# Fill of a transformer layer: direct rows for tile 0, part of the weight splitting behind the last chunk

## The chip, the cores and the metric

One core of one Trainium2 chip runs the whole kernel in one launch. The metric is the device time of an execution in microseconds. A profiled execution gives the traces shown here.

## The reference, cut to what matters

The input x (64 batches, 64 rows, 64 modes, complex) gives a token matrix h of 64 x 64 tokens by 1024 columns. A layer of attention and a layer of routed low-rank experts follow.

```python
h = tok_ref(A_abslog, A_phase, x, 1024)          # 2 * Re(sum_n C_n (A-1)/log A * A^t), t < 1024
qkv = layernorm(h) @ Wqkv                        # 32 query heads of 32, one shared key and value head
scores = q k^T * 32**-0.5 + alibi, causal; probs = softmax(scores)
h = h + (probs @ v) @ Wo
q = layernorm(h) @ Wq_w.T; scores = q @ keys.T   # 64 experts, the best 16, softmax over them
z = layernorm(h) @ A_w.T, gated by expert
h = h + z_gated @ B_w.T * 2
```

All is float32. The kernel keeps that accuracy on TensorE by splitting each operand into a high and a low float16 part, scaled by a power of two for the weights, and by three products (high by high, high by low, low by high).

## The kernel before, in words

**Phase 1, the chunks.** h is made in 16 chunks of 4 rows (for all 64 batches). For each chunk VectorE makes four products (`r_product`, L1078, and `d_product`, L1082), GpSimd two sums (L925, L927), TensorE the turned input (L490) and the contraction (L500), and ScalarE copies the result out of PSUM into `krow` (L741). SP stores it to `h_rows` in DRAM (`store_k`, L370). Before the chunks, VectorE computes phases in sixteen small dependent steps (L979 to L1006), three multiplications `unit` by `times` (L1010) and a rounding, while GpSimd multiplies out the exponent table (L903).

**Weights.** They come in beside the chunks. A weight's scale needs its sum of magnitudes (`weight_sum`, L725, ScalarE), a spread over the partitions on TensorE (`spread_bound`, L479) and a few dependent steps on VectorE (`weight_scale`, L1027 to L1032). The high part is then a scaled copy on ScalarE, and the low part a scaled difference on VectorE. For Wqkv these stand in the chunks: ScalarE's L753 behind chunks 1 to 8, VectorE's L1110 behind chunks 4 to 11. Wo takes the place of Wqkv in `stage`, piece by piece (L380, behind the low part of the same piece), and ScalarE sums piece k behind chunk k + 7. Behind the last chunk A_w and B_w are turned by TensorE in sixteen steps (`prepare`, L533), with the high part on ScalarE (L763) and the low part on VectorE (L1126), and Wo is split in four quarters (`split_wo`, ScalarE L769, VectorE L1160).

**Phase 2, the tiles.** 32 tiles of 128 tokens pass through a pipeline that is written out by hand for each engine: step i holds attention of tile i, the projection of tile i - 1, the experts of tile i - 2, and the normalisation of tile i + 1. Each engine takes its instructions in the order of the program, SP its DMAs too, and waits only on semaphores. A tile is loaded from `h_rows` (L388); its statistics (L1146, L1149) go to GpSimd for the reciprocal root (L945 to L956); it is normalised (L1153), split into high rows (ScalarE, L789) and low rows (VectorE, L1184), turned by a DMA transposition (L421) and multiplied by Wqkv: keys and values (L551), the first half of the queries, the turned keys (L639), the second half (L569). Then follow scores (L587), mask and maximum (L1281, L1290), exponentials (ScalarE, L870), attention (L604) and the projection by Wo (L551). `stay_busy` (L562) puts 14 filler matmuls ahead of tiles 0 and 1.

## Time and profile before

| what | us |
|---|---|
| median of 3 runs | 1350.7 |
| lowest and highest | 1348.41, 1351.93 |
| the profiled execution's own time | 1350.07 |
| its span in the profile | 1348.3 |
| TensorE busy in the span | 1278.7 |
| VectorE busy | 1001.4 |
| ScalarE busy | 742.3 |
| GpSimd busy | 219.7 |

The time of an execution is a little over its span; what is read from the trace lies within the span and is counted from its start. The chunks end at about 132 us, the steady loop of tiles begins at about 220.

### The profile page before, as it was taken

The page shows a single profiled execution, that of the slowest core. Times are in us where ns is not written, and L with a number is a line of the kernel's source. Part 1 is how long each engine was busy: PE and PEld are TensorE (multiplying, and loading weights), DVE is VectorE, ACT ScalarE, POOL GpSimd, SP SyncE. Part 2 cuts the span into 40 slices and gives each one's busy share as a digit, 9 for nine tenths or more (in the row PEclk, how much of TensorE's full clock was granted, in tenths as well). Part 3 has the DMA queues.
Part 4 walks back from the last instruction along what each step waited for, and adds up shares of the span by engine and source line. Part 5 has one row for each costly group of instructions (what it writes and reads, how often), then busy time and mean ns, then how long its engine had stood idle before and what let it go on. Part 6 is the DMA issues. An engine that isn't in the chain of part 4 may idle for free.

```text
span 1348.3 us, 39804 instructions
## 1 busy us (share of the span) xinstructions
PE 1278.7 (95%) x15572; PEld 861.7 (64%) x15572; DVE 1001.4 (74%) x1716; ACT 742.3 (55%) x2820; POOL 219.7 (16%) x437
## 2 busy tenths in 40 slices
PE   2788779999999999999999999999999999999998
PEld 2566566666666666666666666666666666666643
DVE  7997777777777777777777777777777777777653
ACT  5666665555555555555555555555555555555430
POOL 2797111111111011001111111111101101111010
PEclk9999899999999999999999999999999999999999
DMA  7489435655565455555555555565555555545432
GB/s 278 117 255 273 105 80 96 119 119 119 118 119 116 107 91 116 102 104 99 105 111 119 119 119 119 118 119 119 116 89 115 97 108 100 104 106 115 103 87 63
DMA packets 330427, 161.24 MB, mean 120 GB/s; under 512 B 302992, under 2 KB 305168, under 8 KB 330272
## 3 DMA queue, kind: packets, MB, share of 16 engines
q1 hardware_dynamic: 329312, 157.26, 53.7%
q8 instruction: 139, 2.28, 0.7%
q10 hardware_dynamic: 960, 1.57, 0.3%
q14 instruction: 16, 0.13, 0.0%
HBM read 49.75 MB, written 33.55 MB: 62 GB/s over the span
## 4 chain that ended last, share of the span: by engine, by line
PE 84%; DVE 6%; ACT 4%; DMA 2%; POOL 2%; issue 1%; ACTq 0%; SPq 0%; DVEq 0%; POOLq 0%
PE ps L551 50%; PE ps L569 23%; PE ps L604 3%; PE ps L587 3%; PE ps L500 2%; ACT arena L870 2%; POOL arena L927 1%; DVE arena L1078 1%; POOL arena L925 1%; DMA stage<-stage 1%; DMA h_rows<-arena 1%; DMA arena<-arena 0%; PE ps L562 0%; PE ps L490 0%; DVE wb_s L1126 0%
## 5 line engine op out<-in xcount | busy, mean ns | idle before, releaser
L870 ACT ACTIVATE arena<-arena 128x64 f32<-128x64 f32 x1024 | 339.9, 333 | 45.6 <-DVE arena L1290 45.6
L569 PE MATMUL ps<-arena,wqkv_s 128*128 128x128 f16 x6144 | 352.1, 219 | 0.0
L569 PEld LDWEIGHTS ps<-arena,wqkv_s 128*128 128x128 f16 x6144 | 346.5, 98 | 0.4
L551 PE MATMUL ps<-wo_s,arena 128*128 128x512 f16 x1536 | 338.4, 380 | 3.5 <-issue 1.9
L551 PEld LDWEIGHTS ps<-wo_s,arena 128*128 128x128 f16 x1536 | 150.0, 98 | 187.3 <-issue 8.1
L945 POOL TENSOR_SCALAR arena<-arena 128x1 f32<-128x1 f32 x64 | 38.4, 599 | 1015.7 <-DVE arena L1243 826.9
L870 ACT ACTIVATION_READ_ACCUMULATOR arena<-arena 128x1 f32 x1024 | 191.7, 187 | 0.0
L780 ACT ACTIVATE arena<-ps 128x512 f16<-128x512 f32 x128 | 76.4, 597 | 191.7 <-PE ps L569 175.5
L551 PE MATMUL ps<-wa_s,arena 128*128 128x512 f16 x768 | 176.2, 379 | 0.0
L551 PE MATMUL ps<-wb_s,arena 128*128 128x512 f16 x768 | 171.0, 379 | 2.3 <-DMA arena<-arena 2.3
L1139 DVE TENSOR_TENSOR arena<-ps,arena 128x512 f16<-128x512 f32 x128 | 85.3, 686 | 96.7 <-ACT arena L780 96.6
L551 PEld LDWEIGHTS ps<-wb_s,arena 128*128 128x128 f16 x768 | 75.1, 98 | 93.4 <-DMA arena<-arena 3.3
L551 PEld LDWEIGHTS ps<-wa_s,arena 128*128 128x128 f16 x768 | 70.5, 98 | 82.0 <-issue 6.0
L825 ACT ACTIVATE arena<-arena 128x1024 f16<-128x1024 f32 x32 | 33.8, 1057 | 144.8 <-DVE arena L1153 144.8
L1153 DVE TENSOR_SCALAR arena<-arena 128x1024 f32<-128x1024 f32 x64 | 51.8, 809 | 61.1 <-POOL arena L956 61.1
L861 ACT ACTIVATE stage<-arena 128x1024 f16<-128x1024 f32 x64 | 67.1, 1049 | 48.9 <-DVE arena L1329 48.9
L1281 DVE SCALAR_TENSOR_TENSOR arena<-ps,consts,arena 128x512 f32<-128x512 f32 x128 | 89.3, 739 | 0.0
L1336 DVE TENSOR_TENSOR stage<-arena,stage 128x1024 f16<-128x1024 f32 x64 | 76.7, 1199 | 5.9 <-ACT stage L861 3.1
L1329 DVE TENSOR_TENSOR arena<-arena 128x1024 f32<-128x1024 f32 x64 | 78.4, 1225 | 2.2
L1290 DVE TENSOR_REDUCE arena<-arena 128x16 f32<-128x1024 f32 x64 | 78.1, 1220 | 2.2
L500 PE MATMUL ps<-arena 128*128 128x256 f32 x256 | 65.5, 404 | 15.0 <-POOL arena L927 7.3
L500 PEld LDWEIGHTS ps<-arena 128*128 128x128 f32 x256 | 47.7, 196 | 28.6 <-issue 8.9
(161 smaller groups left out, 1418.8 us busy)
## 6 DMA issues: line engine op xcount, KB each, us to landing
arena<-h_rows SPq DMA_DIRECT2D x64, 512.0 KB, 4.4
h_rows<-arena SPq DMA_DIRECT2D x32, 512.0 KB, 5.7
out_rows<-arena SPq DMA_DIRECT2D x32, 512.0 KB, 3.1
stage<-in_L_attn_Wqkv SPq DMA_DIRECT2D x1, 4352.0 KB, 13.4
stage<-in_L_attn_Wo SPq DMA_DIRECT2D x8, 512.0 KB, 7.7
wb_s<-in_L_ffn_A_w SPq DMA_DIRECT2D x1, 2048.0 KB, 18.0
wo_s<-in_L_ffn_B_w SPq DMA_DIRECT2D x1, 2048.0 KB, 22.9
arena<-in_x ACTq DMA_DIRECT2D x12, 128.0 KB, 4.6
```

The lines of the kernel that those rows point to most:

```text
L500: mm = pe.matmul(k_bank[h % 2][:, q * RW_:(q + 1) * RW_], d_full[b][:, h * DW_ + q * P:h * DW_ + (q + 1) * P], r_full[b][:, h * RW_:(h + 1 ...
L551: mm = pe.matmul(dst, xt[:, s, k, :], w[:, ws, k, cols], start=(k == 0 and n == 0), stop=(k == ktiles - 1 and n == 2))
L569: mm = pe.matmul(bank[BANK_OF[user]][:, (m % 4) * P:(m % 4 + 1) * P], wqkv_s[:, ws, k, m * P:(m + 1) * P], x1T[:, s, k, :], start=(k == 0 ...
L780: act.activation(dst, bank[BANK_OF[user]], cp).then_inc(done, 1)
L861: act.activation(p_rows[:, p, 0, :], probs[:, p * HP:(p + 1) * HP], cp).then_inc(probs_hi, 1)
L870: ins = act.activation(v, v, ACT.Exp, bias=nmax[:, h:h + 1], accum_out=ssum[:, h:h + 1])
L1139: dve.tensor_tensor(t[:, 1, k0:k0 + nk, :].rearrange("p k t -> p (k t)"), bank[BANK_OF[user]], t[:, 0, k0:k0 + nk, :].rearrange("p k t -> ...
L1153: dve.tensor_scalar(dst, src, mv[:, l, 0:1], rs[:, l, 5:6], ALU.subtract, ALU.mult).then_inc(done, 1)
L1281: dve.scalar_tensor_tensor(probs[:, cols], bank[f"sc{n}"], c_score, alibi[:, cols], ALU.mult, ALU.add).then_inc(free[f"sc{n}"], 1)
L1290: dve.tensor_reduce(nmax[:, hh], p3[:, hh, :], AX, ALU.max, negate=True).then_inc(max_ready, 1)
L1329: dve.tensor_tensor(p3[:, hh, :], p3[:, hh, :], srec[:, hh].unsqueeze(2).broadcast_to([P, 16, SEQ]), ALU.mult).then_inc(probs_ready, 1)
L1336: dve.tensor_tensor(p_rows[:, n, 1, :], probs[:, n * HP:(n + 1) * HP], p_rows[:, n, 0, :], ALU.subtract).then_inc(probs_lo, 1)
```

## The change

It does these things:

- **Direct rows.** Tile 0 is gathered in `x0`, an unused low part of `wo_s`. The first 56 rows of its two batches come from `h_rows`, as soon as chunk 13 is stored. The last 8 rows of each come from `krow` by four small copies behind each of chunks 14 and 15 (`first_rows`). TensorE turns the normalised rows (two groups of four transposes), ScalarE takes the high half from PSUM into `x1T`, and VectorE the low half. The DMA transposition of tile 0, its high and low rows and its 14 filler matmuls are gone.
- **Wqkv and Wo.** Low parts 4 to 7 of Wqkv move from the loop of chunks 8 to 11 to behind chunk 15. With them go the loads of pieces 4 to 7 of Wo (behind the last store) and their sums (on ScalarE, behind the first eight prepares). The scale of Wo is computed in step 0, and its quarters are split in the order 2, 3, 0, 1 in steps 0 and 1. The scales of A_w and B_w come ahead of the last contraction.
- **Prepares.** The sixteen stand in four places: eight behind the last contraction, four behind the transposes of tile 0, and four between the query tiles of tile 0.
- **GpSimd.** Its exponent table waits for VectorE's sixteen small steps. The small tiles of the normalisation move out of the arena, and the zeroed blocks wait for the last contraction only.
- **Order of step 0.** In VectorE's step 0 the normalisation of tile 1 comes behind the low keys, the statistics and a quarter of Wo, and its low rows behind the first maximum.

Core of the diff:

```diff
+            def first_rows(n, b):
+
+                wait(sp, krow_ready, HC * (n + 1))
+                src = krow[b].rearrange("p (h w) -> p h w", h=HC)
+                for c in range(2):
+                    for l in range(2):
+                        at = c * SEQ + n * HC
+                        sp.dma_start(x0[at:at + HC, l * HALF:(l + 1) * HALF],
+                                     src[l * BATCH + c:l * BATCH + c + 1, :, :]).then_inc(x0_in, 16)
...
+            first_rows(early, 0)
+            wait(sp, k_stored[1], 32 * early // 2)
+            for c in range(2):
+                sp.dma_start(x0[c * SEQ:c * SEQ + early * HC, :],
+                             h_dram[c * SEQ:c * SEQ + early * HC, :]).then_inc(x0_in, 16)
+            first_rows(CHUNKS - 1, 1)
             store_k(CHUNKS - 1, 1)
+            for k in range(KT // 2, KT):
+                load_wo(k)
+            wait(sp, x0_in, 16 * 10)
             phase1_over(sp)
...
-            load(h_in, 0, h_loaded)
...
-            for n in range(len(PREPS)):
+            for n in range(KT):
                 prepare(n)
-            pe.wait_ge(prep_free, len(PREPS))
+            pe.wait_ge(krow_ready, SEQ)
+            pe.wait_ge(xn1_ready, 1)
+            for half in range(2):
+                for k in range(4):
+                    mm = pe.transpose(bank[f"wide{1 + half}"][:, k * P:(k + 1) * P],
+                                      xn1[:, (4 * half + k) * P:(4 * half + k + 1) * P], eye)
+                mm.then_inc(x0_columns, 1)
+            for n in range(KT, KT + 4):
+                prepare(n)
...
                         if m == 3:
                             fill("q_0", i, mm)
+                        if isinstance(i, int) and i == 0:
+                            if m == 1:
+                                spread_bound(OW, bank["wide0"][:, 0:P])
+                            prepare(KT + 4 + m)
...
+            spare = [z_rows, zT.rearrange("p s k t -> p (s k t)")] + [
+                attT[:, half, :, :].rearrange("p k t -> p (k t)") for half in range(2)]
+            for k in range(KT // 2, KT):
+                wo_sum(k, spare[k - KT // 2])
+            for half in range(2):
+                act.wait_ge(x0_columns, half + 1)
+                act.activation(x1T[:, 0, 4 * half:4 * half + 4, :].rearrange("p k t -> p (k t)"),
+                               bank[f"wide{1 + half}"], cp).then_inc(x0_hi, 1)
+            for n in range(KT, KT + 4):
+                prepare(n)
...
-            pool.wait_ge(poles_copied, 2)
+            pool.wait_ge(dve_steps, PHASE_STEPS)
...
-            with dve.Fori(2, 2 + KT // 2) as j:
+            with dve.Fori(2, 2 + KT // 4) as j:
                 for b in range(2):
                     chunk(2 * j + b, b)
                     wait(dve, wqkv_hi, 2 * j + b - 3)
+                    low_wqkv(bass.ds(2 * j + b - 4, 1))
+            with dve.Fori(2 + KT // 4, CHUNKS // 2) as j:
                 for b in range(2):
                     chunk(2 * j + b, b)
+            dve.wait_ge(wqkv_hi, KT)
+            for k in range(KT // 2, KT // 2 + 2):
+                low_wqkv(slice(k, k + 1))
+            weight_scale(AW, BW, bank["sc3"][:, 0:2 * P])
+            for k in range(KT // 2 + 2, KT):
+                low_wqkv(slice(k, k + 1))
```

How the instructions stand, word for word, in three places. First VectorE behind its last chunk, before:

```order
L1117 TENSOR_REDUCE scales<-wo_sums 128x1 [waits wsum]
L1027 TENSOR_REDUCE scales<-ps 128x3 [waits wmax_spread]
L1028 TENSOR_SCALAR scales<-scales 128x3 [waits dve_steps]
L1029 TENSOR_SCALAR scales<-scales 128x3 [waits dve_steps]
L1030 RECIPROCAL scales<-scales 128x3 [waits dve_steps]
L1031 TENSOR_SCALAR scales<-scales 128x3 [waits dve_steps]
L1032 TENSOR_SCALAR scales<-scales 128x3 [waits dve_steps]
```

and now (L1172 is a low part of Wqkv):

```order
L1172 SCALAR_TENSOR_TENSOR wqkv_s<-stage,scales,wqkv_s 128x1088 [waits wqkv_hi]
L1172 SCALAR_TENSOR_TENSOR wqkv_s<-stage,scales,wqkv_s 128x1088
L1092 TENSOR_REDUCE scales<-ps 128x2 [waits wmax_spread]
L1093 TENSOR_SCALAR scales<-scales 128x2 [waits dve_steps]
L1094 TENSOR_SCALAR scales<-scales 128x2 [waits dve_steps]
L1095 RECIPROCAL scales<-scales 128x2 [waits dve_steps]
L1096 TENSOR_SCALAR scales<-scales 128x2 [waits dve_steps]
L1097 TENSOR_SCALAR scales<-scales 128x2 [waits dve_steps]
L1172 SCALAR_TENSOR_TENSOR wqkv_s<-stage,scales,wqkv_s 128x1088 [waits wscale]
L1172 SCALAR_TENSOR_TENSOR wqkv_s<-stage,scales,wqkv_s 128x1088
```

Two low parts stand ahead of the scales and two behind them, and the scale of Wo is no longer among them.

Second, ScalarE behind its last copy of the chunks, now (L773 sums a piece of Wo, L834 is the high half of tile 0, L815 the high part of a prepare):

```order
L815 ACTIVATE wa_s<-ps,scales 128x512 [waits prep_full,wscale]
L815 ACTIVATE wa_s<-ps,scales 128x512 [waits prep_full] x7
L773 ACTIVATE arena,wo_sums<-stage 128x1024 [waits wo_in2]
L773 ACTIVATE arena,wo_sums<-stage 128x1024 [waits wo_in3]
L773 ACTIVATE arena,wo_sums<-stage 128x1024 [waits wo_in0]
L773 ACTIVATE arena,wo_sums<-stage 128x1024 [waits wo_in1]
L834 ACTIVATE arena<-ps 128x512 [waits x0_columns] x2
L815 ACTIVATE wb_s<-ps,scales 128x512 [waits prep_full] x4
L858 ACTIVATE arena<-ps 128x128 [waits small_full]
```

The four sums stood between the copies of chunks 11 to 15; now they stand ahead of the high half of tile 0.

Third, VectorE in step 0, from the last prepare to the low rows of tile 1, now (L1206 low queries, L1238 low keys, L1213 statistics, L1227 a quarter of Wo, L1369 and L1378 mask and maximum, L1251 low rows):

```order
L1206 TENSOR_TENSOR arena<-ps,arena 128x512 [waits q_hi,dve_steps]
L1238 TENSOR_TENSOR arena<-ps,arena 32x2x64 [waits keys_hi]
L1238 TENSOR_TENSOR arena<-ps,arena 32x2x64 x3
L1246 TENSOR_TENSOR arena<-arena 128x128 [waits v_hi]
L1213 BN_STATS norms<-arena 128x6 [waits h_loaded]
L1213 BN_STATS norms<-arena 128x6
L1216 BN_AGGR norms<-norms 128x2 [waits stats1]
L1227 SCALAR_TENSOR_TENSOR wo_s<-stage,scales,wo_s 128x2048 [waits wo_hi]
L1206 TENSOR_TENSOR arena<-ps,arena 128x512 [waits q_hi]
L1220 TENSOR_SCALAR arena<-arena,norms 128x1024 [waits rstd_steps1]
L1369 SCALAR_TENSOR_TENSOR arena<-ps,consts,arena 128x512 [waits sc0_full,alibi_in]
L1369 SCALAR_TENSOR_TENSOR arena<-ps,consts,arena 128x512 [waits sc1_full]
```

The maximum (L1378) and the low rows (L1251) follow. Before, the statistics, two quarters of Wo and the normalisation stood ahead of the low queries, and the low rows ahead of the second low queries.

## Rows read from the trace of the kernel before

**Rows 1.** The page, part 1: busy us, share of span, instructions.

```profile
PE 1278.7 (95%) x15572; PEld 861.7 (64%) x15572; DVE 1001.4 (74%) x1716; ACT 742.3 (55%) x2820; POOL 219.7 (16%) x437
```

**Rows 2.** Timeline of TensorE: start us, us, engine, line, operation, count, idle before.

```profile
128.16 3.88 PE L500 MATMUL ps<-arena 128*128 128x256 f32 x16 [0.91 <-POOL arena L927]
...
153.63 6.06 PE L562 MATMUL ps<-wqkv_s 128*128 128x512 f16 x14 [4.19 <-DVE wb_s L1126]
...
159.52 0.86 PE L551 MATMUL ps<-wqkv_s,arena 128*128 128x64 f16 x24
...
165.70 5.52 PE L569 MATMUL ps<-arena,wqkv_s 128*128 128x128 f16 x96
...
173.60 3.19 PE L562 MATMUL ps<-wqkv_s 128*128 128x512 f16 x14
...
178.22 0.87 PE L551 MATMUL ps<-wqkv_s,arena 128*128 128x64 f16 x24 [1.42 <-DMA arena<-arena]
...
199.80 12.21 PE L551 MATMUL ps<-wo_s,arena 128*128 128x512 f16 x48 [1.46 <-issue]
...
219.82 0.30 PE L639 MATMUL ps<-ident,arena 128*128 128x128 f32 x1 [1.75 <-ACT arena L804]
```

**Rows 3.** Timelines of GpSimd and VectorE, the first 27 us.

```profile
4.96 4.07 POOL L903 TENSOR_TENSOR arena<-arena 128x2304 f32<-128x2304 f32 x1 [4.11 <-DVE arena L987]
...
5.14 3.94 DVE L980 TENSOR_SCALAR arena<-arena 128x64 f32<-128x64 f32 x1
...
23.76 0.32 POOL L914 TENSOR_TENSOR arena<-arena 128x64 f32<-128x64 f32 x1
...
24.43 1.25 POOL L916 TENSOR_TENSOR arena<-arena 128x64 f32<-128x64 f32 x1
...
25.42 1.61 DVE L1055 TENSOR_TENSOR arena<-arena 128x1280 f32<-128x1280 f32 x1
```

**Rows 4.** Timelines of VectorE and GpSimd in the chunks.

```profile
91.15 1.41 DVE L1110 SCALAR_TENSOR_TENSOR wqkv_s<-stage,scales,wqkv_s  x1
...
91.37 3.43 POOL L927 TENSOR_TENSOR arena<-arena 128x1024 f32<-128x1024 f32 x1
...
109.74 2.36 POOL L927 TENSOR_TENSOR arena<-arena 128x1024 f32<-128x1024 f32 x1
```

**Rows 5.** Timeline of SP's queue: issue start us, us of issuing.

```profile
118.77 2.15 SPq L380 DMA_DIRECT2D stage<-in_L_attn_Wo  x1
...
172.10 1.98 SPq L421 DMA_TRANSPOSE arena<-arena  x1
```

**Rows 6.** The page, part 6: DMA issues, KB each, median us to landing.

```profile
arena<-h_rows SPq DMA_DIRECT2D x64, 512.0 KB, 4.4
...
stage<-in_L_attn_Wo SPq DMA_DIRECT2D x8, 512.0 KB, 7.7
```

**Rows 7.** Timeline of ScalarE.

```profile
127.78 1.05 ACT L725 ACTIVATE wa_s<-stage 128x1024 f16<-128x1024 f32 x1
...
175.26 0.35 ACT L870 ACTIVATE arena<-arena 128x64 f32<-128x64 f32 x1 [2.10 <-DVE arena L1290]
```

**Rows 8.** Timeline of VectorE behind the last chunk.

```profile
134.23 0.17 DVE L1032 TENSOR_SCALAR scales<-scales 128x3 f32<-128x3 f32 x1
...
143.56 1.29 DVE L1146 BATCH_NORM_STATS2 arena<-arena 128x6 f32<-128x512 f32 x2 [1.75 <-DMA arena<-h_rows]
...
166.43 2.35 DVE L1160 SCALAR_TENSOR_TENSOR wo_s<-stage,scales,wo_s 128x2048 f16<-128x2048 f32 x1
...
168.70 0.69 DVE L1139 TENSOR_TENSOR arena<-ps,arena 128x512 f16<-128x512 f32 x1
...
170.72 1.22 DVE L1184 TENSOR_TENSOR arena<-arena 128x1024 f16<-128x1024 f32 x1
...
172.58 1.40 DVE L1281 SCALAR_TENSOR_TENSOR arena<-ps,consts,arena 128x512 f32<-128x512 f32 x2
...
216.92 0.81 DVE L1153 TENSOR_SCALAR arena<-arena 128x1024 f32<-128x1024 f32 x1 [1.96 <-POOL arena L956]
```

**Rows 9.** Busy time by stretch, around the filler matmuls; PEclk is the granted clock.

```profile
155.00:157.50 2.50, 2.50 (x8) 0.85 (x7) 2.50 (x2) 0.77 (x1) 0.00 (x0) 0.50 0.65 205
```

More of the change, by code:

```diff
@@ L1196, in step @@
                     normalise(0, h_in, xn1, i + 1, xn1_ready)
+                    split_wo(3)
                 if on("ffn") and not (isinstance(i, int) and i == LAST):
                     low_x2(i)
+                if isinstance(i, int) and i == -1:
+                    dve.wait_ge(x0_in, 16 * 10)
+                    norm_stats(0, x0, 0)
+                    for n in range(4, KT):
+                        prepare(n)
+                    normalise(0, x0, xn1, 0, xn1_ready)
+                    for half in range(2):
+                        dve.wait_ge(x0_hi, half + 1)
+                        dve.tensor_tensor(x1T[:, 1, 4 * half:4 * half + 4, :].rearrange("p k t -> p (k t)"),
+                                          bank[f"wide{1 + half}"],
+                                          x1T[:, 0, 4 * half:4 * half + 4, :].rearrange("p k t -> p (k t)"),
+                                          ALU.subtract).then_inc(x0_lo, 1)
+                    dve.wait_ge(wsum, OW - 1 + KT)
+                    dve.tensor_reduce(scales[:, OW, 0:1], wo_sums[:, :], AX, ALU.max).then_inc(wmax, 1)
+                    for n in range(KT, KT + 4):
+                        prepare(n)
+                    return
@@ new lines, in step @@
+                if first:
+                    for n in range(KT + 4, len(PREPS)):
+                        prepare(n)
+                    weight_scale(OW, OW, bank["wide0"][:, 0:P])
+                    link(dve.scalar_tensor_tensor(c_score, inv[QW], SOFT_SCALE, inv[QW], ALU.mult, ALU.mult))
+                    link(dve.tensor_tensor(c_proj, inv[QW], inv[OW], ALU.mult))
+                    link(dve.scalar_tensor_tensor(c_ffn, inv[AW], FFN_SCALE, inv[BW], ALU.mult, ALU.mult))
+                    low_keys(i)
+                    low_values(i, odd)
@@ L1199, in step @@
                 if on("next") and not early:
[L1200 removed]
+                    wait(dve, h_loaded, 16 * (i + 1))
                     norm_stats(0, h_in, i + 1)
[L1202 to L1208 removed]
@@ L1209, in step @@
-                if on("attn"):
-                    if not early:
-                        low_keys(i)
-                        low_values(i, odd)
-                if isinstance(i, int) and i == 0:
-                    low_rows(i)
+                if on("attn") and not first and not early:
+                    low_keys(i)
+                    low_values(i, odd)
+                if first:
+                    split_wo(0)
                 elif on("next") and not early:
@@ L1297, in step @@
                     row_max(0)
+                    if first:
+                        low_rows(i)
                 if on("proj") and not last:
@@ L1303, in step @@
                     row_max(1)
+                    if first:
+                        split_wo(1)
                 if on("ffn"):
@@ L1313, in step @@
                     low_rows(i)
-                if isinstance(i, int) and i == -1:
-                    for n in range(KT + 4, len(PREPS)):
-                        prepare(n)
-                    split_wo(0)
-                    split_wo(1)
                 if on("ffn"):
@@ L1348, in step @@
                     scale(0)
+                    if first:
+                        split_wo(2)
                 if on("proj") and not last:
```

159 lines of the change are left out of this document (82 added, 77 removed).

## The prediction

> **What bounds the kernel now.** I read the page first: TensorE is busy for 95% of the span [rows 1], so a tile in the steady loop costs what its matmuls cost, and the change touches none of them there. What can move is the fill, before TensorE runs without a gap. The timeline of TensorE gives its landmarks [rows 2]: the last chunk's contraction starts at 128.16 us, the first product of tile 0 (keys and values) at 159.52, that of tile 1 at 178.22, the first projection at 199.80, and 219.82 is the last time that it waits. All behind that is matmul work of fixed length, so the change is worth what it moves the start of the first projection. The timelines of VectorE, ScalarE, GpSimd and the queue of SP say what sets these landmarks: between 130 and 200 us the chain hops between VectorE and ScalarE (splitting, scaling, softmax of tiles 0 and 1), and TensorE mostly waits for them.
>
> **Start.** GpSimd's exponent table (4.07 us at 4.96) ran beside VectorE's sixteen small steps, and the second of these took 3.94 us where its neighbours take 0.2 [rows 3]. Now GpSimd waits until the sixteen are done, so this stall of 3.7 us goes. What is late next: VectorE's three multiplications that follow read two operands from SBUF, as L1055 does. While such an instruction runs GpSimd stands still, and one that is pending gets in when it ends: L916 began to wait at 24.43, took 1.25 us where L914 of the same size takes 0.32, and ended at 25.68, after L1055 had been issued at 25.42 [rows 3]. So GpSimd takes its 4 us behind the first multiplication and the other two stand still instead. I take +0.1 us; the bounds are +0.3 and -2.7 (3.7 less the 1.0 us that the rounding behind them would wait for GpSimd's end, if they ran beside it). The Trainium skill (SBUF — State Buffer, "Who interferes with whom") says that a VectorE instruction with two SBUF inputs contends with a GpSimd instruction that reads SBUF, and that the later one is blocked for the whole instruction. By that rule the start gains nothing; without it, 2.7 us.
>
> **Chunks 8 to 15.** Four low parts of Wqkv (L1110, 1.41 us) leave the loop. Each held up GpSimd's sum, which takes 3.43 us beside one and 2.36 without [rows 4]. TensorE hardly lived on that: the contraction and the transposes of a chunk fill its time, and before the last contraction it still waited 0.91 us for GpSimd [rows 2]. So some 0.9 us is gained up to the last chunk, not the four times 1.07 that GpSimd gains. But two of the low parts now stand right behind VectorE's last chunk, while GpSimd makes the sum that the last contraction waits for. One gets in ahead of it (+1.1, [rows 4]); were both ahead, +2.2. Net: the last contraction starts at about 128.4, +0.2 (bounds -0.9 and +1.3). The scales of A_w and B_w come from VectorE before it ends and are hidden.
>
> **To the first product.** Before, the rows of tile 0 went to DRAM and back, and the product started 31.4 us behind the last contraction. Now the last four rows of each token go straight to x0 by eight small copies, four behind each of the last two chunks. They, the statistics, GpSimd's six steps and the normalisation give the normalised rows at about 142 (9 to 10 us behind ScalarE's last copy out of PSUM), and TensorE's transposes them turned at 143. What comes last is another wait: ScalarE's queue has the four sums of Wo ahead of the high half of x0. Their loads are issued behind the four small copies and the last store: from 136.3 on, 2.1 us for each issue [rows 5], so the last goes out at 142.5. Behind two stores such a load took 7.7 us to land, and 512 KB of h_rows in the steady loop 4.4 [rows 6]; the last of the four has only its sisters ahead of it, so I take 4.4. The last part of Wo is there at 147 (bounds 145 and 150), its sum (1.05 us and its read-out, [rows 7]) at 148.3, two copies and a subtraction of some 0.65 us later (L1139, [rows 8]) x0 is split, and the product starts at about 150.2: 9.3 us earlier than before. The direct rows have some 4 us in hand, so their own price decides nothing.
>
> **From there to tile 1.** What had been done before the product now lies behind it. Transposes, copies and low parts 12 to 15 stand between the four query tiles of the first half, and a query half is 5.52 us of matmul at full clock [rows 2]. TensorE has had no work from about 145.5 to 150.2. Before, a wait of 4.2 us stood ahead of the 14 filler matmuls, which took 6.06 us at a granted clock of 0.50 (the level of 1.2 GHz, [rows 9]) against 3.19 for the same 14 at full clock [rows 2]. So the first five or six us of this stretch run at the low level too, and cost 2.6 us more. Sum: keys and values 0.9, four query tiles 5.5, four prepares 2.0, the spread 0.3, the clock 2.6: VectorE has the last low part at about 162.4.
> Then, one behind the other on VectorE: scale of Wo and the constants 2.0 (nine dependent steps like L1032); low queries, keys and values 2.1 (168.70 to 170.72 before); statistics of tile 1 1.6 (1.29 and the aggregate); a quarter of Wo 2.35; second low queries 0.7; the reciprocal root on GpSimd, some 2.0, which the quarter of Wo (two SBUF inputs) keeps waiting, so 1.4 beyond these 0.7; normalisation 0.8; scores, mask and first maximum 2.6 (172.58 to 175.26 before); low rows 1.2 [rows 7, 8]. That is 14.7: the low rows of tile 1 end at 177.1, where they ended at 171.9 [rows 8]. The lead of 9.3 us has become a lag of 5. ScalarE's exponentials start about when they did (176 against 175.26).
>
> **To the first projection.** The DMA transposition of tile 1 took 6.1 us from issue to product (172.10 to 178.22, [rows 2, 5]), so the product of tile 1 starts near 183: +4.7. ScalarE waits for its keys, then come the second half of the exponentials, the low probabilities (195.9) and, new in step 1 on VectorE, another quarter of Wo (2.35) ahead of scores, maximum and low attention. The projection starts at 204.0 if the product of tile 1 runs at full clock, and at 206.4 if not, against 199.80. So +4.2 or +6.6, I take +5.3. The projection itself took 12.21 us [rows 2], partly at the low level, and TensorE's waits ahead of it are no shorter now: no difference. Behind it the order is as before.
>
> **Sum.** 0.1 and 0.2 lie within these landmarks; the end moves by +5.3. The profiled execution took 1350.07 us (span 1348.3 and 1.8 around it), 0.6 below the median of 1350.7. Forecast: 1350.07 + 5.3 = **1355.4 us**. What a measurement of this kernel can tell is 0.3%, 4.05 us: faster is below 1346.65, slower above 1354.75.
>
> **Rivals.**
> - *TensorE leads (faster).* The second query half of tile 0 would end at 166.9 against 171.2, 4.2 earlier. If the VectorE work behind it fits into gaps, that lead stays: 1350.07 - 4.2 = 1345.9. For it: VectorE idles several times in this stretch before the change, and mine is a sum of queue places, each of which can be off. Against: the low rows of tile 1 would have to end by 167.7, and the last low part alone is ready at 162.4. It decides if the 14.7 us of VectorE work between them shrink below 5.5, or the last sum of Wo is there by 138. Chance 0.12.
> - *The clock and the loads are kinder.* Wo lands at 145 and the query tiles run at full clock: 2.0 + 2.6 us less, 5.3 - 4.6 = +0.7: 1350.8. For it: the loads of Wo have the queues for themselves for once. Against: the granted clock was low behind a wait of this length [rows 2, 9]. One of the two alone gives 1352.8 to 1353.4. Chance 0.24 for one or both.
> - *The start is not blocked.* VectorE's multiplications with broadcast operands run beside GpSimd: 2.7 less, 1352.7. For it: in the trace no multiplication with two broadcast operands met GpSimd. Against: L916 and L1055 [rows 3], which differ from them in nothing else. Chance 0.10.
> - *The loads are late.* Issues and stores are slower than in my sum and Wo lands at 150, or the last contraction slips by 1.1 more: +8 to +9.5: 1358 to 1359.6. Chance 0.10.
> - *The direct rows do not arrive early.* If they queue behind the store of chunk 14 until 141 or later they take over from Wo, and the change would not do what it says. It would add 1 to 2 us to the forecast and is inside its range.
>
> **How the numbers follow.** My forecast (+3 to +7.5: 1353 to 1357.6) has 0.44. Faster 0.12 from the first rival. Slower: 0.36 of my forecast and 0.10 of the late loads, and 0.05 of the others, 0.51. The rest, 0.37, is within 0.3%. The range leaves out half of the first rival and the end of the late loads: 1346.3 to 1359.5.
>
> **What would show it.** Right: in the profile after, the exponent table of GpSimd is stretched to 5 us or the second of VectorE's multiplications takes over 4; the last contraction starts at 128 to 129; ScalarE is idle until its fourth sum of Wo near 147, and the first product starts 2 us behind; low clock around 152; VectorE's low rows of tile 1 near 177 and the first projection near 205. Wrong: the first product before 147; low rows of tile 1 before 173, where VectorE's work behind the prepares is shorter or earlier than in my sum; a first projection before 200, and with it a faster kernel.

## The result and the profile after

The changed kernel takes 1356.62 us (median of 6 runs, 1354.89 to 1358.49), the kernel before, in the same job, 1350.63. The ratio is **1.0047, with a 95% interval of 1.0037 to 1.0057**: slower by 0.5%. The profiled execution took 1356.25 us with a span of 1354.5, 6.2 more than the span of 1348.3 before.

TensorE's timeline of the kernel after, with the rows that answer to [rows 2] (line 592 was 551, 610 was 569, 603 was 562, 686 was 639):

```profile
127.81 3.85 PE L533 MATMUL ps<-arena 128*128 128x256 f32 x16 [1.95 <-issue]
...
142.63 1.94 PE L576 MATMUL ps<-ident,arena 128*128 128x128 f32 x8 [6.28 <-DVE arena L1220]
144.36 3.42 PE L566 MATMUL ps<-ident,wo_s 128*128 128x128 f32 x16
152.84 1.44 PE L592 MATMUL ps<-wqkv_s,arena 128*128 128x64 f16 x24 [5.06 <-DVE arena L1275]
...
176.44 5.71 PE L603 MATMUL ps<-wqkv_s 128*128 128x512 f16 x14 [2.19 <-ACT arena L850]
183.79 0.87 PE L592 MATMUL ps<-wqkv_s,arena 128*128 128x64 f16 x24 [1.63 <-DMA arena<-arena]
...
204.31 12.76 PE L592 MATMUL ps<-wo_s,arena 128*128 128x512 f16 x48 [2.13 <-DVE arena L1206]
```

The reader is to see a lead turn into a lag. The last contraction starts 0.35 us earlier than before, and the first product 6.7 us earlier. But it stands behind a wait of 5.06 us, and the product of tile 1 and the first projection come 5.6 and 4.5 us later than before. TensorE's next wait, for the keys of tile 2, ends at 224.90 instead of 219.82 [rows 2]: +5.1.

ScalarE's timeline says what the first product waited for:

```profile
145.90 1.06 ACT L773 ACTIVATE arena<-stage 128x1024 f16<-128x1024 f32 x1 [8.82 <-DMA stage<-in_L_attn_Wo]
...
149.74 1.06 ACT L773 ACTIVATE arena<-stage 128x1024 f16<-128x1024 f32 x1 [0.18 <-DMA stage<-in_L_attn_Wo]
...
150.80 1.06 ACT L834 ACTIVATE arena<-ps 128x512 f16<-128x512 f32 x2
```

TensorE had turned the normalised rows by 144.6 (142.63 + 1.94), but the high half of x0 (L834) stands behind four sums of Wo. ScalarE was idle for 8.8 us ahead of the first of them, and the last waited for its load. SP's queue, which issues these loads:

```profile
127.39 5.41 SPq L402 DMA_DIRECT2D wo_s<-arena  x4
132.85 0.89 SPq L410 DMA_DIRECT2D wo_s<-h_rows  x2
133.78 2.45 SPq L402 DMA_DIRECT2D wo_s<-arena  x4
136.28 1.38 SPq L377 DMA_DIRECT2D h_rows<-arena  x2
137.71 5.07 SPq L387 DMA_DIRECT2D stage<-in_L_attn_Wo  x4
```

Taken one by one, the four issues of Wo took 2.01, 2.00, 0.47 and 0.46 us, and the last began at 142.31.

VectorE and GpSimd, from the last low part to the low rows of tile 1, answering to [rows 8]:

```profile
164.12 0.75 DVE L1197 SCALAR_TENSOR_TENSOR wb_s<-ps,scales,wb_s 128x512 f16<-128x512 f32 x1 [1.03 <-ACT wb_s L815]
...
170.22 2.30 DVE L1227 SCALAR_TENSOR_TENSOR wo_s<-stage,scales,wo_s 128x2048 f16<-128x2048 f32 x1
...
174.48 0.81 DVE L1220 TENSOR_SCALAR arena<-arena,norms 128x1024 f32<-128x1024 f32 x1 [1.24 <-POOL norms L1020]
...
177.78 1.21 DVE L1251 TENSOR_TENSOR arena<-arena 128x1024 f16<-128x1024 f32 x1
```

```profile
170.50 2.10 POOL L1009 TENSOR_SCALAR norms<-norms 128x1 f32<-128x1 f32 x1 [29.07 <-DVE norms L1216]
```

GpSimd's first step of the reciprocal root, on one column, takes 2.10 us beside the quarter of Wo on VectorE. For tile 0, with no such neighbour, the same step took 0.22.

Behind 220 us the waits of TensorE are few. The view of waits, first of the kernel before, then of the changed one (us in total, times, longest); the line left out is a wait for VectorE of 1.4 us in both:

```profile
PE ps L551 <- DMA arena<-arena: 2.3, 2, 1.2
PE ps L639 <- ACT arena L804: 1.8, 1, 1.8
...
PE ps L551 <- issue: 0.5, 2, 0.3
PE ps L604 <- DMA stage<-stage: 0.5, 1, 0.5
```

```profile
PE ps L592 <- DMA arena<-arena: 2.7, 3, 1.2
PE ps L686 <- ACT arena L865: 1.8, 1, 1.8
...
PE ps L592 <- issue: 1.1, 4, 0.3
PE ps L645 <- DMA stage<-stage: 0.6, 1, 0.6
```

All five add up to 6.5 and 7.6 us. The difference of 1.1 is the rest of the span: 5.1 + 1.1 = 6.2.

### The profile page after: what moved, and what is told of

Its sections match the earlier page's. It is cut to its first block, busy times and chain, and to the rows that moved or that the text cites. A ratio compares the mean times of both kernels' runs of the same rounds, so it can differ in the third digit from the quotient of the medians.

```text
span 1354.5 us, 39752 instructions
## 1 busy us (share of the span) xinstructions
PE 1276.1 (94%) x15566; PEld 862.6 (64%) x15566; DVE 1004.4 (74%) x1723; ACT 743.1 (55%) x2822; POOL 219.0 (16%) x437
## 4 chain that ended last, share of the span: by engine, by line
PE 82%; DVE 6%; ACT 4%; DMA 2%; SPq 2%; POOL 2%; issue 2%; ACTq 0%; DVEq 0%; POOLq 0%
PE ps L592 50%; PE ps L610 23%; PE ps L628 3%; PE ps L645 3%; PE ps L533 2%; ACT arena L934 1%; DMA arena<-arena 1%; DVE arena L1143 1%; POOL arena L990 1%; POOL arena L992 1%; PE ps L523 1%; SPq L471 1%; SPq L402 1%; DMA stage<-in_L_attn_Wo 1%; DVE arena L1075 0%
## 5 line engine op out<-in xcount | busy, mean ns | idle before, releaser
L1009 POOL TENSOR_SCALAR norms<-norms 128x1 f32<-128x1 f32 x64 | 39.9, 624 | 1029.0 <-DVE norms L1331 829.1
L1206 DVE TENSOR_TENSOR arena<-ps,arena 128x512 f16<-128x512 f32 x128 | 85.2, 685 | 97.8 <-ACT arena L841 97.7
L1220 DVE TENSOR_SCALAR arena<-arena,norms 128x1024 f32<-128x1024 f32 x63 | 51.0, 810 | 62.4 <-POOL norms L1020 62.4
L1369 DVE SCALAR_TENSOR_TENSOR arena<-ps,consts,arena 128x512 f32<-128x512 f32 x128 | 89.3, 739 | 0.0
L1378 DVE TENSOR_REDUCE arena<-arena 128x16 f32<-128x1024 f32 x64 | 78.1, 1220 | 2.2
```

Source lines behind the costliest of these rows:

```text
L1206: dve.tensor_tensor(t[:, 1, k0:k0 + nk, :].rearrange("p k t -> p (k t)"), bank[BANK_OF[user]], t[:, 0, k0:k0 + nk, :].rearrange("p k t -> ...
L1220: dve.tensor_scalar(dst, src, mv[:, l, 0:1], rs[:, l, 5:6], ALU.subtract, ALU.mult).then_inc(done, 1)
L1369: dve.scalar_tensor_tensor(probs[:, cols], bank[f"sc{n}"], c_score, alibi[:, cols], ALU.mult, ALU.add).then_inc(free[f"sc{n}"], 1)
L1378: dve.tensor_reduce(nmax[:, hh], p3[:, hh, :], AX, ALU.max, negate=True).then_inc(max_ready, 1)
```

## The experiments

Each kernel was timed beside the kernel before on the same chip. Single traces differ by up to 1.4 us in when the last contraction starts (127.65 to 129.07), so times are compared by their ratios, and places in the trace by their distance from that contraction where it matters.

**1. The half of Wo back in the chunks, direct rows kept.** The four low parts of Wqkv, the loads and the sums of Wo stand where they stood before the change.

```diff
-            for n in range(6, 6 + KT // 2):
+            for n in range(6, 6 + KT):
                 store_k(n - 1, (n - 1) % 2)
                 load_wo(n - 6)
...
-            for k in range(KT // 2, KT):
-                wo_sum(k, spare[k - KT // 2])
...
-            with dve.Fori(2, 2 + KT // 4) as j:
+            with dve.Fori(2, 2 + KT // 2) as j:
```

> The changed kernel, but the loads, low parts and sums of Wqkv and Wo stay in the chunks as before the change; the direct rows, the places of the prepares and the order of step 0 stay. Theory A (the half of Wo behind the last chunk costs the time: its sums stand ahead of the high half of tile 0): the first product of tile 0 starts near 148 instead of 152.8, right behind the prepares and at full clock, VectorE's last low part of a prepare ends near 158 instead of 164.9, and the time is some 6 us below the changed kernel, 1350 to 1351. Rival B (the prepares between the query tiles and the late scale of Wo cost it, the sums are hidden by them): the first product comes earlier, but the low rows of tile 1 end after 177 and the time stays within 2 us of the changed kernel, 1355 or more.

Measured: 1349.58 us, ratio to before 0.9998 (0.9989 to 1.0007), span 1347.8. TensorE:

```profile
146.00 2.93 PE L564 MATMUL ps<-ident,wo_s 128*128 128x128 f32 x16
148.77 0.86 PE L590 MATMUL ps<-wqkv_s,arena 128*128 128x64 f16 x24
...
177.47 0.88 PE L590 MATMUL ps<-wqkv_s,arena 128*128 128x64 f16 x24 [1.56 <-DMA arena<-arena]
...
198.00 12.83 PE L590 MATMUL ps<-wo_s,arena 128*128 128x512 f16 x48 [2.43 <-DVE arena L1197]
```

The first product follows the prepares without a gap and at full clock. What was moved behind the last chunk (half of Wo, with the four low parts of Wqkv) costs the whole slowdown: spans 1347.8 against 1354.5, ratios 0.9998 against 1.0047. The other parts together are worth nothing that can be measured, although the first product is 10.8 us earlier than before. VectorE's low rows of tile 1 say where that lead goes:

```profile
171.46 1.22 DVE L1242 TENSOR_TENSOR arena<-arena 128x1024 f16<-128x1024 f32 x1
```

They end at 172.68, where they ended at 171.94 before the change [rows 8]: what stood ahead of the first product now stands in VectorE's queue behind it, and the lead is gone. The projection is 1.8 us earlier all the same, since from the low rows to it it takes 25.3 us instead of 27.9. Of that 1.5 is the DMA transposition of tile 1, which took 4.6 us from issue (172.86) to product instead of 6.1. The projection itself then took 12.83 us instead of 12.21, and the span is 0.5 shorter.

**2. The four sums behind the high half.** Loads and low parts stay behind the last chunk; only the place of the sums in ScalarE's queue (and of their maximum in VectorE's) changes.

```diff
-            for k in range(KT // 2, KT):
-                wo_sum(k, spare[k - KT // 2])
             for half in range(2):
                 act.wait_ge(x0_columns, half + 1)
...
             for n in range(KT, KT + 4):
                 prepare(n)
+            for k in range(KT // 2, KT):
+                wo_sum(k, spare[k - KT // 2])
```

> The changed kernel, but ScalarE takes the high half of tile 0 and prepares 8 to 11 ahead of the four late sums of Wo, and VectorE the maximum of the sums behind its low parts 8 to 11. Theory A: the first product starts near 148 (TensorE's prepares end there), TensorE then waits about 2.7 us for the spread of Wo's maximum, the last low part ends near 160.5 (4.4 earlier than in the changed kernel), and the time is 1352 to 1353. Rival B: the first product moves, the time does not: 1356.

Measured: 1351.65 us, ratio 1.0008 (0.9999 to 1.0017), span 1349.8. TensorE:

```profile
147.53 0.86 PE L592 MATMUL ps<-wqkv_s,arena 128*128 128x64 f16 x24
...
152.96 0.49 PE L512 MATMUL ps<-ident,scales 128*128 128x128 f32 x2 [1.44 <-DVE scales L1282]
```

The time is slightly below the 1352 to 1353 of the theory, and TensorE waits 1.44 us for the maximum of Wo, not 2.7. So about 5 of the 6 us are the place of the sums: the loads are as late as in the changed kernel, but nothing of tile 0 stands behind them.

The span is still 2.0 us above that of experiment 1 (the ratios differ by 0.0010, within their uncertainty). The wait of 1.44 us is not the reason: counted from the last contraction, the low rows of tile 1 end after 45.1 us here and 45.0 there. The two part at the product of tile 1:

```profile
178.01 1.46 PE L592 MATMUL ps<-wqkv_s,arena 128*128 128x64 f16 x24 [2.52 <-DMA arena<-arena]
```

The 14 fillers took 4.97 us instead of 5.79 and ended 2.52 us ahead of it instead of 1.56. Product and first queries then took 1.46 and 6.33 us instead of 0.88 and 5.52: 1.4 us, by the low clock. The next experiments meet this place again.

**3. Fillers ahead of the first product.** 22 filler matmuls of 0.22 us in the wait of 5.06 us.

```diff
+            pe.wait_ge(wqkv_lo, KT)
+            for _ in range(22):
+                pe.matmul(bank["wide0"], wqkv_s[:, 0, 0, 0:P], wqkv_s[:, 0, 0, 0:HALF], start=True, stop=True)
```

> The changed kernel with 22 filler matmuls on TensorE ahead of tile 0, behind prepares 8 to 11; nothing else. The first product stays at 152.8. Theory (the low granted clock in the first product and query tile costs some 2.6 us): granted clock 1.0 from 148 on, the query tiles of the first half end 2.4 us earlier, VectorE's last low part near 162.5, time 1354 to 1355. Rival (ScalarE and VectorE pace this stretch, the clock costs nothing): the same time, 1356.6.

Measured: 1356.45 us, ratio 1.0048 (1.0034 to 1.0061): a miss, no gain. The first product and the queries did run at full clock (keys and values 0.86 us instead of 1.44), and the low rows of tile 1 ended at 177.1 instead of 179.0. But then:

```profile
174.57 5.09 PE L606 MATMUL ps<-wqkv_s 128*128 128x512 f16 x14 [1.62 <-ACT arena L853]
182.06 1.46 PE L595 MATMUL ps<-wqkv_s,arena 128*128 128x64 f16 x24 [2.40 <-DMA arena<-arena]
183.33 6.44 PE L613 MATMUL ps<-arena,wqkv_s 128*128 128x128 f16 x96
...
204.03 13.04 PE L595 MATMUL ps<-wo_s,arena 128*128 128x512 f16 x48 [3.35 <-DVE arena L1209]
```

The 14 fillers ahead of tile 1 ended 2.40 us before its product could start, and product and queries ran at the low level (1.2 GHz, granted clock 0.50). Of the gain of 1.9 us 0.3 is left at the projection, and nothing at TensorE's wait for the keys of tile 2 (224.91, as in the changed kernel).

**4. The start.** GpSimd's exponent table begins as early as before.

```diff
-            pool.wait_ge(dve_steps, PHASE_STEPS)
+            pool.wait_ge(poles_copied, 2)
```

> The changed kernel, but GpSimd's exponent table starts as before the change, without the wait for VectorE's sixteen small steps. Theory (VectorE and GpSimd exclude each other either way, only the place of the stall moves): VectorE's second small step takes 3.9 us again, its three multiplications 3.0 us instead of 6.7, and the time is that of the changed kernel within 0.3 us. Rival (the wait gains something elsewhere, in ScalarE's tables): 1 to 3 us slower.

Measured: 1356.23 us, ratio 1.0046 (1.0032 to 1.0059), as the changed kernel. The rows are read in the section on the prediction.

**5. A quarter of Wo out of step 0** of the changed kernel, into step 1.

```diff
-                if first:
-                    split_wo(0)
-                elif on("next") and not early:
+                if on("next") and not early and not first:
...
+                        split_wo(0)
                         split_wo(1)
```

> The changed kernel with one quarter of Wo's low part (2.30 us on VectorE) moved from step 0, where it stood between the statistics of tile 1 and the second low queries, to step 1 beside the other quarter, ahead of tile 1's low attention. Theory (between the last low part and the low rows of tile 1 VectorE is a queue, and GpSimd's reciprocal root stands still behind this quarter): the normalisation of tile 1 starts at 172.3 instead of 174.48, the low rows end near 176.9 instead of 178.99, the product of tile 1 starts at 181.7 instead of 183.79, and the time falls by 1.5 to 2.2 us, to 1354.4 to 1355.1. Rival (this stretch is set by something else, TensorE's query tiles or ScalarE's half of Wo, or the moved quarter costs the same 2.3 us ahead of the projection): the low rows may end earlier, the first projection starts at 204.3 as before, and the time stays at 1356.6.

Measured: 1355.57 us, ratio 1.0039 (1.0025 to 1.0052), half of the expected gain; the intervals overlap with the changed kernel's. The first half of the theory held: normalisation at 172.44 and product of tile 1 at 181.75, 2.0 earlier. The second did not: that product stood behind a wait of 2.47 us and ran at the low level (1.46 and 6.47 us), as in experiment 3, and the projection started at 203.75, 0.6 earlier.

**6. Both: direct rows alone, and the quarter moved.** The edits of experiments 1 and 5.

> Direct rows alone (half of Wo and the low parts of Wqkv back among the chunks) with the same quarter of Wo moved to step 1. Theory: the two edits add up, since each acts on its own place of the chain: low rows of tile 1 end near 170.5 instead of 172.7, product of tile 1 at 175.3, projection at 195.9 to 196.5 instead of 198.0, time 1349.6 less 1.5 to 2.2, 1347.4 to 1348.1, ratio to the kernel before 0.998. Rival (the moved quarter is paid again ahead of the projection, where ScalarE's exponentials have less cover now): 1349.6.

Measured: 1349.31 us, ratio 0.9986 (0.9975 to 0.9996). The interval overlaps with that of experiment 1, so the two cannot be told apart by their times; the expected 0.998 lies inside it. The trace speaks for the rival's outcome. From the last contraction to the product of tile 1 it takes 47.9 us instead of 49.8 in experiment 1, but product and queries then take 1.43 and 6.59 us, and to the projection it is 69.9 instead of 70.3. The cause is at least in part not the rival's (the quarter paid again) but the low clock; experiment 10 tells them apart.

**7. Fillers ahead of the first projection**, first attempt, on the kernel of experiment 6: 9 fillers into the PSUM bank of the projection, behind the wait for that bank.

```diff
+                if isinstance(i, int) and i == 1:
+                    take_bank(pe, "o_0", i)
+                    for _ in range(9):
+                        pe.matmul(bank["wide1"], wqkv_s[:, 0, 0, 0:P], wqkv_s[:, 0, 0, 0:HALF], start=True, stop=True)
                 emptied(pe, "a_1", i)
```

> The same as the run with direct rows and the moved quarter, and 9 filler matmuls behind the last attention of tile 1, in the 2.4 us in which TensorE waits for VectorE's low attention ahead of the first projection. Theory (the projection pays for the low clock that follows this wait, 12.83 us against 48 times 0.228, 10.9): the granted clock stays at 1.00 and the projection takes 10.9 to 11.3 us; the time falls by another 1.5 to 1.9, to 1345.6 to 1346.5. Rival 1 (ScalarE's copies of tile 2's keys set what follows, so that the wait of 1.77 us behind that projection grows by what the projection saves): no gain. Rival 2 (the clock falls for the waits ahead of the fillers too): fillers at low clock run past the low attention and cost up to 1 us.

Measured: 1351.48 us, ratio 1.0010 (1.0000 to 1.0019), slower than without:

```profile
197.27 4.00 PE L656 MATMUL ps<-wqkv_s 128*128 128x512 f16 x9 [2.11 <-DVE arena L1201]
201.06 11.47 PE L590 MATMUL ps<-wo_s,arena 128*128 128x512 f16 x48
```

The bank came free only when VectorE had read the first half of tile 0's attention out of it. So the fillers started with most of the wait behind them, 2.11 us of it, and ran at the low level (4.00 us for nine). VectorE's second half ended at 197.73, from where the projection could have started: the fillers put it off by some 3.2 us, which is less than their own length.

**8. Two groups of fillers** in the changed kernel: the 22 of experiment 3, and ahead of tile 1

```diff
-                        stay_busy("wide0", 14)
+                        stay_busy("wide0", 24)
```

> The changed kernel with 22 filler matmuls ahead of the first product, as in the run that gained nothing, and 24 instead of 14 ahead of the product of tile 1. Theory (the 1.9 us that the first fillers gained up to the low rows of tile 1 were given back because TensorE then stood idle for 2.40 us ahead of the product of tile 1 and ran it, the keys and the first queries at the low clock): the fillers now reach to 181.9, product and queries of tile 1 run at the full clock, the projection starts near 202.3 instead of 204.03, time 1354.3 to 1355. Rival (the gain is lost on ScalarE or VectorE, whatever TensorE's clock): 1356.4 again, with tile 1's queries at full clock.

Measured: 1353.17 us, ratio 1.0016 (1.0007 to 1.0025), better than expected. It differs from experiment 3 (ratio 1.0048) by ten fillers:

```profile
174.21 6.90 PE L606 MATMUL ps<-wqkv_s 128*128 128x512 f16 x24 [1.56 <-ACT arena L853]
181.71 0.87 PE L595 MATMUL ps<-wqkv_s,arena 128*128 128x64 f16 x24 [0.60 <-DMA arena<-arena]
182.42 5.52 PE L613 MATMUL ps<-arena,wqkv_s 128*128 128x128 f16 x96
```

So the gain of the first group is kept once the second keeps the clock. The trace has the projection at 202.24, 1.8 earlier than in experiment 3, and the end at 1353.2, 1.5 earlier. The ratios differ by 0.0032, 4.3 us, with an uncertainty of some 2.2. The profiled execution was the slowest of its eleven (1354.99 us), so the 1.5 of the spans is rather too small; how much beyond it is real stays open.

**9 to 11. The same with direct rows alone, and on the kernel before.** Experiment 10 is experiment 6 with 24 fillers ahead of the product of tile 1; 9 adds 11 more ahead of the first projection, into a bank that nobody uses there; 11 is the kernel before with 6 fillers at that place. (The expectations call this place "behind tile 1's last attention"; the attention matmuls of that step are tile 0's. And the 0.1 us that they take over from experiment 7 should be 0.6: fillers from 197.27, the projection possible from some 197.8.)

```diff
                 if isinstance(i, int) and i == 1:
+                    stay_busy("wide0", 11)
                 emptied(pe, "a_1", i)
```

> Direct rows, the quarter of Wo moved to step 1, 24 instead of 14 fillers ahead of the product of tile 1, and 11 fillers right behind tile 1's last attention into a PSUM bank that nobody uses there (in the run before with fillers at this place they waited for the bank of the projection itself until 197.27, began 0.1 us before the projection could, and put it off by 3.8 us). Theory (what these kernels pay at both places is the low clock of TensorE, since the count of fillers was made for the time they take at the low level): product and queries of tile 1 at the full clock, projection from about 196.7 in 10.9 to 11.5 us instead of 13.12 from 198.27; time 1349.3 less 1.6 less 1.7: 1345.5 to 1346.5, ratio to before near 0.996. Rival (behind the projection ScalarE's copies of tile 2's keys, released by VectorE's normalisation of tile 2 at 217.2, set the next wait): the projection is shorter and the wait behind it longer by the same, 1347.7 as without the second fillers.

> The same without the 11 fillers ahead of the projection. Theory: 1.6 us below the kernel with 14 fillers at tile 1 (1349.3): 1347.3 to 1348, with product and queries of tile 1 in 0.87 and 5.52 us instead of 1.43 and 6.59. Rival (VectorE's three quarters of Wo in a row set the projection, not TensorE's queries): 1349.3.

> The kernel before with 6 fillers behind tile 1's last attention, in the 1.46 us ahead of its first projection, and nothing else. Theory: the projection takes 10.9 to 11.4 instead of 12.21 us and the time falls by 0.8 to 1.2, to 1349.5 to 1350.2. Rival (the wait behind the projection grows by what it saves, or the fillers start late): no difference from 1351.0.

Measured: experiment 10 has 1348.43 us, ratio 0.9990 (0.9980 to 0.9999), its product and queries at 0.87 and 5.52 us as expected. The ratio cannot be told from experiment 6's. In the traces the way from the last contraction to the projection is 68.9 us instead of 69.9, and to the keys of tile 2 it is 89.0 instead of 90.9: of the 1.95 us that the moved quarter gains at the product of tile 1, the low clock had taken 1.0 by the projection. Experiment 9 was expected at 0.996 and missed it: 1349.68 us, ratio 1.0002 (0.9992 to 1.0011), although its projection took 10.53 us:

```profile
197.34 10.53 PE L590 MATMUL ps<-wo_s,arena 128*128 128x512 f16 x48
...
217.04 0.30 PE L686 MATMUL ps<-ident,arena 128*128 128x128 f32 x1 [3.10 <-ACT arena L863]
217.18 7.15 PE L608 MATMUL ps<-arena,wqkv_s 128*128 128x128 f16 x96
```

The rival was right, and more than right: the wait behind the projection grew to 3.10 us, and the second query half of tile 2 then ran at the low level first, 7.15 us instead of 5.52. Experiment 11 has 1351.38 us, ratio 1.0014 (1.0005 to 1.0023): no gain either, if anything a loss. Its six fillers began at 197.68 when the clock had already fallen, and took 2.74 us where 1.4 were to be filled.

**12. A third group**, 12 fillers in that wait of 3.10 us, on the kernel of experiment 9.

```diff
+                    if isinstance(i, int) and i == 2:
+                        stay_busy("wide0", 12)
                     wait(pe, keys_copied, i + 1)
```

> The kernel with direct rows, the moved quarter, 24 and 11 fillers, and 12 more fillers behind tile 2's first query half, in the 3.10 us in which TensorE waits there for ScalarE's copies of the keys. Theory (the projection of 10.53 us was paid for by this wait, which grew from 1.78 to 3.10, and by the low clock behind it, where the second query half took 7.15 instead of 5.52 us): the second half takes 5.5 to 5.6, its start stays at 217.2, and the time falls by 1.4 to 1.8 from 0.0002 above the kernel before to about 0.9990 of it, that is no better than the kernel without the last two groups of fillers. Rival (the loss has another cause further on): 1.000 as before.

Measured: **1347.64 us, ratio 0.9978 (0.9969 to 0.9987)**, more gain than expected; of all kernels tried the furthest below the kernel before, by 0.2%. The interval of its 11 runs does not contain 1, but 0.2% is less than the 0.3% that the prediction takes as what a measurement can tell.

```profile
214.30 2.75 PE L601 MATMUL ps<-wqkv_s 128*128 128x512 f16 x12
217.55 0.30 PE L688 MATMUL ps<-ident,arena 128*128 128x128 f32 x1 [0.50 <-ACT arena L865]
217.69 5.52 PE L608 MATMUL ps<-arena,wqkv_s 128*128 128x128 f16 x96
```

The second half takes 5.52 us. The spans differ by 1.8 us from experiment 9 (1347.9 and 1346.1), as expected; the ratios by 0.0024, 3.2 us, with an uncertainty of some 1.8. What of that is real beyond 1.8 stays open. Against experiment 10, which has neither of the last two groups, nothing is shown: the intervals of the ratios overlap, the spans are 1346.1 and 1346.4, and from the last contraction to the end of tile 2's second query half it is 94.5 us here and 94.6 there. The shorter projection (10.53 us instead of 12.21) is paid back in full by the longer wait for the keys of tile 2.

## Why the prediction was right, step by step

The forecast was 1355.4 us, slower, and the measured 1356.62 is inside its range. The direction and its cause were right: the sums of Wo, waiting for their loads, hold up the first product, and the queue of VectorE behind it turns the lead into a lag. That the number is so close is partly luck, as terms that were off by 1 to 3 us cancel. By its own steps:

- **Start: +0.1 predicted, 0.0 measured.** The stall goes where it was expected to go. In the changed kernel the table on GpSimd and the three multiplications on VectorE stretch each other:

```profile
8.96 5.10 POOL L967 TENSOR_TENSOR arena<-arena 128x2304 f32<-128x2304 f32 x1 [8.10 <-DVE arena L1070]
```

```profile
8.91 6.70 DVE L1075 TENSOR_TENSOR arena<-arena 128x1024 f32<-128x1024 f32 x3
```

  In experiment 4, with the table early, the same lines read

```profile
5.15 3.97 DVE L1044 TENSOR_SCALAR arena<-arena 128x64 f32<-128x64 f32 x1
...
12.70 2.95 DVE L1075 TENSOR_TENSOR arena<-arena 128x1024 f32<-128x1024 f32 x3
```

  3.8 us leave the small step and 3.75 join the multiplications. The rounding behind them starts at 15.64 in the changed kernel and in the kernel before. That is the rule of the Trainium skill (SBUF — State Buffer, "Who interferes with whom"), by which a VectorE instruction with two SBUF inputs and a GpSimd instruction that reads SBUF block each other; the trace agrees. The rule as cited covers the three multiplications; the small step of experiment 4 has one tensor from SBUF as input and stood still for as long. The rival of an unblocked start (0.10) is excluded.
- **Last contraction: 128.4 predicted, 127.81 measured**, within the bounds. GpSimd's last sum took 3.40 us, as beside one low part, as in the forecast.
- **First product: 150.2 predicted, 152.84 measured.** The mechanism is right (experiment 2 shows it by undoing it), a term is mis-sized. The last load of Wo went out at 142.31, as the sum had it (142.5), and was there at 149.7: 7.4 us, not the 4.4 of a load in the steady loop. The prediction chose the lower of its two rows; [rows 6] had 7.7 for these very loads, and the page's median for them after the change is 7.4. Cost of the mistake: 2.6 us at the first product. That the issue came on time is luck: the first of the four began 1.4 us late (137.71 instead of 136.3), and the last two took 0.5 us each instead of 2.1.
- **From product to last low part: 12.2 predicted, 12.0 measured.** The terms that the prediction names add up to 11.3; its 162.4 holds another 0.9 without a name. The low clock is there as forecast (granted clock 0.50 from 152.5 to 157.5): keys and values took 1.44 us instead of 0.86, the first query tile 2.75 instead of 1.50. With the prepares between them that is 2.4 us, where 2.6 was forecast. Experiment 3 removes just this and gains 1.9 us at the low rows.
- **From there to the low rows of tile 1: 14.7 predicted, 14.1 measured** (164.87 to 178.99). The quarter of Wo blocks GpSimd's root as said, and experiment 5 gets back 2.0 us by moving it.
- **Product of tile 1 and projection: 183 and 204.0 (full clock) or 206.4 predicted, 183.79 and 204.31 measured.** Here errors cancel. The chain arrived 1.9 us late at the low rows, but only 0.8 late at the product. From the end of the low rows to the product it took 4.8 us, where it took 6.3 before (171.94 to 178.22 [rows 2, 8]). The term is the DMA transposition, 6.1 us from issue to product in the sum; SP's queue after the change has

```profile
179.19 2.00 SPq L454 DMA_TRANSPOSE arena<-arena  x1
```

  and the product at 183.79, 4.6 us later. Why it was shorter was not settled. And the better of the two clocks came. The prediction took the middle, +5.3, for what was +4.5.
- **The end: no difference predicted behind the projection, 1.7 measured.** The prediction put this term at nothing, on the ground that the order behind the projection is as before. The projection took 12.76 us instead of 12.21, and small waits in the loop add 1.1; with +4.5 they make the 6.2. Why the loop waits more often for issue (four times instead of two) was not settled; with direct rows alone it does so three times (experiment 9) or once (experiment 10).
- **The rivals.** TensorE did not lead, since VectorE's queue between last low part and low rows took 14.1 us against the 5.5 at which that rival decides. Even with the first product at 148.77 (experiment 1) the time was that of the kernel before. The direct rows came early enough, with ScalarE as the last to arrive. The loads were not kinder but nearly as late as in the rival of late loads (149.7, where that has 150). That rival put the end at +8 or more. Its late loads came and cost 2.6 us at the first product, but the steps behind took 3.4 us less than forecast: 0.2 up to the last low part, 0.6 up to the low rows, 1.1 up to the product of tile 1, 0.5 from there to the projection, and 1.1 that the middle between the two clocks had added.
- **The signs.** The table of 5.10 us, the low clock around 152 and the first projection near 205 came as named. ScalarE was idle only until its first sum, at 145.9, and the fourth stood at 149.7, not near 147; the first product came 3.1 us behind it, not 2; the low rows ended at 179.0, not near 177.

What the prediction did not see: it named the sums of Wo as what comes last at the first product, but not that putting them behind the high half of tile 0 in ScalarE's queue would return 5 of the 6 us.

## What to carry to other kernels

A queue that runs in program order makes whatever stands ahead of critical work critical: before moving loads and sums "into the idle time", look at what stands behind them on the engine that consumes them, and put the consumer of a late transfer behind the work that has its data already. A lead on one engine is worth what the slowest queue behind it leaves of it: 10.8 us at the first product (experiment 1) were gone at the low rows of tile 1. A count of filler matmuls is tuned to one length of wait and one clock: when the wait shifts, the fillers end too soon or start too late, and a gain made upstream is given back at the next wait. So judge a gain in a fill only at the last wait before the steady loop, and after a wait has moved, look at the granted clock behind it.

## What was not expected of the hardware

- The same 14 fillers ahead of tile 1 took 3.19 us [rows 2], 5.71, 5.09 and 4.88 us in four kernels, by when the clock rose under them (granted 1.00 all along in the first, 0.50 up to 180.0 and 0.68 in the 2.5 us behind it in the second). The longest was not the worst: it ended latest, left a wait of 1.63 us, and the product ran at full clock (0.87), while behind the shorter ones TensorE idled for 2.40 and 2.47 us and the product took 1.46.
- How late the low level shows: in experiment 3 the granted clock was still 0.87 in the stretch in which the product of tile 1 waited, and 0.50 behind it. The view of stretches (the last three columns are granted clock, DMA share and GB/s):

```profile
177.50:180.00 2.50, 2.16 (x8) 0.73 (x6) 2.47 (x4) 2.50 (x17) 0.00 (x0) 0.81 0.60 115
180.00:182.50 2.50, 0.44 (x9) 0.45 (x10) 2.46 (x3) 1.71 (x11) 0.00 (x0) 0.87 1.07 290
182.50:185.00 2.50, 2.50 (x36) 2.50 (x34) 2.50 (x2) 1.39 (x8) 0.00 (x0) 0.50 0.05 18
```

- Issues on SP's queue, of 8 KB or of 512 KB each, cost about 2 us or about 0.5. Of the four small copies at 127.39, behind a store, the first two took 2.11 and 2.02 us and the other two 1.19 together; the four at 133.78 took 2.45 us together. The four loads of Wo at 137.71, behind a store too, took 2.01, 2.00, 0.47 and 0.46 us, where [rows 5] has 2.15 for one behind a store. So the price of one such issue must not be multiplied by their number.
